# Edge passes of graph layers 1 and 2: biases folded into the weights' last row, gates read from the product banks, one copy moved to VectorE

## The chip, the cores and the metric

The kernel runs on one core of a Trainium2 chip. The metric is the device time of one execution in microseconds (us); lower is better. Four compute engines take part, each with an instruction queue of its own that is worked strictly in order: TensorE (PE, matrix products and transposes, results in PSUM banks), VectorE (DVE), ScalarE (ACT), GpSimd (POOL, which here only issues gathers and scatters). SyncE (SP) issues the plain transfers. They meet at semaphores.

## What is computed

Four graph layers over 50,000 nodes of 128 features and 25,000 edges sorted by destination. Each layer reads the nodes' features `x`, forms something for each edge from the rows of its source and its destination, sums it by destination, updates the nodes and normalizes each row. The change touches the part of layers 1 and 2 that works on the edges. In the reference, cut to that:

```python
# layer 1
Bx = x @ WB + bB
Cx = x @ WC + bC
Ax = x @ WA + bA
m = Bx[row] + Cx[col] + (edge_attr @ WE + bE)
m = jax.nn.sigmoid(m) * Ax[row]
agg = jax.ops.segment_sum(m, col, num_segments=x.shape[0])
return jax.nn.relu(agg + (x @ Wres + bres))
# layer 2
Q = (x @ Wq + bq).reshape(n, HEADS, DK)
K = (x @ Wk + bk).reshape(n, HEADS, DK)
V = (x @ Wv + bv).reshape(n, HEADS, DK)
scores = jnp.sum(Q[tgt] * K[src], axis=-1) / math.sqrt(DK)
```

Between layers the driver adds `x` and normalizes the row, so each row that layers 1 and 2 read has the sum zero over its 128 features; the edge attributes have no such property.

## The kernel before

**Tiles and steps.** Edges and nodes are worked in tiles of 125 rows, four tiles (`G = 4`) to a step. An edge pass (`edge_pass(l)`) has 50 steps for the 25,000 edges. In layer 1 it carries beside it 100 steps of `LoneNodes1`, which gives every node the update that it has without an edge: two such steps for each edge step. Layer 2's pass has no lone steps.

**One edge step of layer 1.** POOL gathers the four tiles of source rows `xs` (L704). SP loads the destination rows `xd` and the edge attributes `ea`; DVE spreads `xd` along runs of equal destination (L863). PE turns the three into the banks `ps_s`, `ps_d`, `ps_e` (L733, L739, L745). ACT copies `ps_s` to `xsT` (L797) and `ps_e` to `eaT` (L800), DVE copies `ps_d` to `xdT` (L891). PE multiplies (L766, L767, L768): for each tile 256 columns of `ps_h`, of which the first 128 are the gate's argument and the last 128 `Ax`. There are two banks `ps_h`, two tiles in each. DVE adds the bias row `brow` to both halves on the way to SBUF (`raise1`, L914), ACT takes the sigmoid of the first half (`use`, L817), DVE multiplies it with the second into `keep` (`use1`, L920). The banks are free for the next step when `raise1` is done.

**One lone step.** PE turns the node rows (L2154, bank `ps_t`), ACT copies them to `xT` (L2169), PE writes the bias into `ps_y` as a product of a row of ones (L2161, one matrix product of 512 columns) and adds four products of 128 columns (L2163). DVE forms max(ps_y, 0) + x (L2379, `total`), then statistics, mean and variance (L2056, L2070), reciprocal (L2093) and offset (L2103); ACT takes the root (L2086) and scales the four tiles (L2115). There is one bank `ps_y`: PE may begin the next lone product when DVE has finished `total`. Sigmoid and root lie in different tables of ACT, so each edge step holds two table loads.

**One edge step of layer 2.** PE writes the three biases as one product of 384 columns (L770), then 256 columns for K and V from `xsT` (L771) and 128 for Q from `xdT` (L772), for each of four tiles, each with a bank `ps_h` of its own. ACT copies V to `keep` and Q to `t1` (L819, L820), DVE multiplies K and Q (L928) and reduces (L895 to L973). PE may write a bank again when DVE has multiplied from it.

**What sets the order.** `pipeline` writes one program for each engine: at tick t it calls each stage with the step t minus its lag. On PE a tick of layer 1 is: the transposes of step t, the products of step t-1, then twice a lone transpose and a lone product; on PE in layer 2 the products stand ahead of the transposes. On ACT: `evac` (the copies), `use`, then twice the lone stages. On DVE: `gather_columns` (L480, the indices for the gather that POOL waits for), `spread_rows`, `raise1` (lag 3), `evac` (lag 2), `use1` (lag 4), then twice the lone stages. Ticks 0 to 19 and the last ones are written out, those between are a loop of ten ticks.

Of the kernel before, what the change touches and what calls it, by code (L numbers as in the profile page):

```python
# [164 lines left out]
class Builder:  # L165
# [361 lines left out]
    def edge_pass(self, l, keep=None, S=None, SS=None, ends=None, mk=None, nm=None, spread=False):  # L527
# [11 lines left out]
        fill, self.filled = not self.filled, True  # L539
        Z = NT // ESTEPS  # L540
        first = lambda st: st.j * -G + (T - G) if spread else st.j * G
        n_got = 16 * G if spread else 32 * G
        with ExitStack() as c2:
# [6 lines left out]
            t1, t2 = sb(c2, "t1", [P, ER, G, D]), sb(c2, "t2", [P, ER, G, 2 * D if l == 1 else D])  # L550
# [27 lines left out]
            if l == 1:  # L578
# [4 lines left out]
                tr_e, ev_e, raised = sem(pre + "tr_e"), sem(pre + "ev_e"), sem(pre + "raised")  # L583
# [52 lines left out]
            if l == 1:  # L636
                W += [(we[:], a["L1_gnn_WE"]), (brow[:, D:2 * D], rows_of(a["L1_gnn_bA"], 128))]
                W += [(lone.w[:], a["L1_gnn_Wres"]), (lone.bias[:], rows_of(a["L1_gnn_bres"], 1))]
                W += [(b3[:, k, :], rows_of(a["L1_gnn_b" + n], 128)) for k, n in enumerate("BCE")]
            if l == 2:  # L640
                W += [(brow[:, k * D:k * D + D], rows_of(a["L2_gnn_b" + n], 128)) for k, n in enumerate("kvq")]
            with ExitStack() as c3:
# [68 lines left out]
                def _(pe):  # L711
# [36 lines left out]
                    def products(st):  # L748
# [42 lines left out]
                def _(act):  # L791
                    A = nc.scalar

                    def evac(st):
                        st.freed(act, prod, ER, per)
                        st.ready(act, tr_s)
                        A.copy(xsT[:, st.slot(ER)], ps_s[:, :, 0:P]).then_inc(ev_s, 1)  # L797
                        if l == 1:
                            st.ready(act, tr_e)
                            A.copy(eaT[:, st.slot(ER)], ps_e[:, :, 0:P]).then_inc(ev_e, 1)  # L800

                    def use(st):
# [7 lines left out]
                        for k, m, h in units(st):  # L810
                            tiles = bass.ds(first(st) + k, m)
                            act.wait_ge(raised if l == 1 else prod, st.j * per + k // m + 1)
# [3 lines left out]
                            if l == 1:  # L816
                                i = A.activation(t1[:, slot, k:k + m, :], t2[:, slot, k:k + m, 0:D], ACT.Sigmoid)  # L817
# [18 lines left out]
                    else:  # L836
                        pipeline(act, ESTEPS, EU, [(0, evac), (2 if l == 1 else 1, use)], beside)

                @block.vector
                def _(dve):  # L840
                    V, ch = nc.vector, Chain(dve, own)

# [23 lines left out]
                    for j in range(XR):  # L866
                        gather_columns(Step(0, j, EU))
                    dve.wait_ge(weights, 16 * len(W))
# [11 lines left out]
                    if l == 1:  # L880
                        ch(V.tensor_tensor(b3[:, 0, :], b3[:, 0, :], b3[:, 1, :], ALU.add))
                        ch(V.tensor_tensor(brow[:, 0:D], b3[:, 0, :], b3[:, 2, :], ALU.add))
                    if l != 1:
# [4 lines left out]
                    def evac(st):  # L888
                        st.freed(dve, prod, ER, per)
                        st.ready(dve, tr_d)  # L890
                        V.tensor_copy(xdT[:, st.slot(ER)], ps_d[:, :, 0:P]).then_inc(ev_d, 1)  # L891
# [17 lines left out]
                    def raise1(st):  # L909
                        slot = st.slot(ER)  # L910
                        st.freed(dve, vec_done, ER, nv)
                        for k, m, h in units(st):
                            dve.wait_ge(prod, st.j * per + k // m + 1)
                            V.tensor_tensor(t2[:, slot, k:k + m, :], h, over_tiles(brow[0:P], m), ALU.add).then_inc(raised, 1)  # L914
# [63 lines left out]
                    if l != 0:  # L978
                        stages += [(3, raise1)] * (l == 1) + [(2, evac), (4 if l == 1 else 3, (use0, use1, use2, use3)[l])]
# [1140 lines left out]
class LoneNodes:  # L2120
# [4 lines left out]
    def __init__(self, b, ctx, pre, l):  # L2125
        self.b = b
# [416 lines left out]
```

## Time and profile before

| | us |
|---|---|
| median of 3 runs | 4891.99 (4885.12 to 4903.9) |
| the profiled execution | 4880.93 |
| its span, first to last instruction | 4879.2 |
| layer 1's edge pass, within the span | about 1125 to 1683 |
| layer 2's edge pass, within the span | about 2025 to 2417 |

| engine | busy us | share of the span |
|---|---|---|
| PE, matrix products | 3712.1 | 76% |
| DVE | 3288.6 | 67% |
| ACT | 2608.9 | 53% |
| POOL | 2454.2 | 50% |

A busy share is an average over stages with different limits, so the profile is read here stage by stage. Times in the views count from the span's start. In a row of the timeline stand the start, the duration, the engine, the line, the operation, what it writes and reads, how many instructions are merged in the row, and in brackets how long the engine was idle ahead of it and for what it waited. A duration runs to the end of the write; the next instruction of the same engine can start a little earlier, so the work of a queue is summed from start to start.

### The profile page before, as it was taken

To read this page: it belongs to the slowest core of one execution; us is meant where nothing else is said; L and a number is where in the kernel's file an instruction comes from. 1 tells how busy PE (TensorE), PEld (TensorE's weight loads), DVE (VectorE), ACT (ScalarE), POOL (GpSimd) and SP (SyncE) were. 2 spreads that over 40 slices of the span, in tenths; PEclk is the share of its full clock that TensorE was granted. 3 is DMA by queue.
4 is the path that set the end of the run, shared out by engine and by line. 5 is a ranking of instruction groups with operands and counts; after the bars stand their busy time and mean duration, and the time that the engine had idled before them with its cause. 6 is when DMAs were issued, how large, how long until landed. Compare 5 with 4: busy or idle time off the path is not lost. (4 is left out here: it accounts for less than half of the span.)

```text
span 4879.2 us, 86910 instructions
## 1 busy us (share of the span) xinstructions
PE 3712.1 (76%) x18778; PEld 2707.9 (55%) x18778; DVE 3288.6 (67%) x14129; ACT 2608.9 (53%) x7379; POOL 2454.2 (50%) x2036
## 2 busy tenths in 40 slices
PE   4777747866999866388655279999995899975997
PEld 3666546645777644266543167777773566652443
DVE  5777777765777676266665268888884555568875
ACT  4676756764888743122200057777774666661222
POOL 6888824774444277666468600000002878751655
PEclk9898979988999976699955589999997888887998
DMA  4666634545666565222111223333322555541332
GB/s 137 186 184 182 181 93 130 147 116 140 198 190 190 164 177 159 66 72 69 41 25 30 60 72 90 89 88 88 87 67 64 139 153 148 149 123 50 93 90 65
DMA packets 400598, 559.68 MB, mean 115 GB/s; under 512 B 167859, under 2 KB 184457, under 8 KB 400168
## 3 DMA queue, kind: packets, MB, share of 16 engines
q1 hardware_dynamic: 237120, 439.40, 30.8%
q0 software_dynamic: 161040, 115.30, 10.4%
q14 instruction: 349, 2.86, 0.2%
q8 instruction: 81, 1.33, 0.1%
q10 hardware_dynamic: 2008, 0.78, 0.1%
HBM read 285.65 MB, written 283.18 MB: 117 GB/s over the span
## 5 line engine op out<-in xcount | busy, mean ns | idle before, releaser
L704 POOL DMA_INDIRECT e_xs<-x_after,e_ixs x600 | 731.4, 1219 | 1429.4 <-DVE e_ixd L480 963.9
L490 POOL DMA_INDIRECT x_after<-m_u_o,m_pcols x400 | 478.7, 1197 | 331.5 <-issue 325.3
L1896 PE MATMUL n_ps_v<-n_w,n_hid 128*125 128x128 f32 x3200 | 376.0, 276 | 34.8 <-ACT n_hid L1926 34.8
L1896 PEld LDWEIGHTS n_ps_v<-n_w,n_hid 128*125 128x125 f32 x3200 | 356.9, 188 | 59.2 <-ACT n_hid L1926 59.2
L1926 ACT ACTIVATE n_hid<-n_ps_f,n_b 128x500 f32<-128x500 f32 x400 | 271.0, 678 | 207.5 <-PE n_ps_f L1890 204.7
L490 POOL DMA_INDIRECT out_x<-m_u_o,m_pcols x200 | 239.5, 1198 | 270.5 <-issue 175.4
L1890 PE MATMUL n_ps_f<-n_hT,n_wg 128*128 128x500 f32 x800 | 352.0, 583 | 0.0
L2115 ACT ACTIVATE e_lone_o<-e_lone_o,e_lone_lnnb,e_lone_lnrs 125x128 f32<-125x128 f32 x800 | 326.5, 480 | 0.0
L797 ACT COPY e_xsT<-e_ps_s 128x500 f32<-128x500 f32 x200 | 112.6, 563 | 387.0 <-PE e_ps_s L733 358.1
L490 POOL DMA_INDIRECT agg<-m_o,m_pcols x200 | 244.0, 1220 | 133.3 <-issue 131.7
L704 POOL DMA_INDIRECT e_xs<-in_x,e_ixs x200 | 249.9, 1249 | 65.7 <-issue 59.1
L704 POOL DMA_INDIRECT e_xd<-in_x,e_ixd x200 | 248.7, 1244 | 61.0 <-issue 58.9
L704 POOL DMA_INDIRECT e_xd<-x_after,e_ixd x200 | 241.8, 1209 | 61.0 <-issue 60.0
L1890 PEld LDWEIGHTS n_ps_f<-n_hT,n_wg 128*128 128x128 f32 x800 | 144.4, 191 | 137.5 <-issue 137.5
L770 PE MATMUL e_ps_h<-e_brow,e 128*125 128x384 f32 x400 | 167.6, 501 | 57.1 <-DVE e_t L928 56.2
L2056 DVE BATCH_NORM_STATS2 e_lone_lnbn<-e_lone_o 125x6 f32<-125x128 f32 x800 | 174.3, 280 | 50.1 <-ACT e_lone_o L2396 44.3
L774 PE MATMUL e_ps_h<-ws,e_xsT 128*125 128x408 f32 x400 | 202.8, 600 | 0.0
L733 PE MATMUL e_ps_s<-ident,e_xs 125*128 125x125 f32 x600 | 106.6, 307 | 123.3 <-DMA e_xd<-x_after,e_ixd 88.0
L891 DVE COPY e_xdT<-e_ps_d 128x500 f32<-128x500 f32 x150 | 101.2, 674 | 145.9 <-PE e_ps_d L739 145.5
L2276 PE MATMUL e_lone_ps_c<-center,e_lone_xT 128*125 128x256 f32 x800 | 194.8, 387 | 1.7 <-DVE e_lone_x L2216 0.9
L1120 ACT COPY m_fT<-m_ps_f 128x500 f32<-128x500 f32 x50 | 28.8, 576 | 274.6 <-PE m_ps_f L1102 274.6
L863 DVE SCALAR_TENSOR_TENSOR e_xd<-e_xd,same_next 125x128 f32<-125x128 f32 x398 | 140.1, 352 | 47.1 <-issue 12.1
(424 smaller groups left out, 10850.3 us busy)
## 6 DMA issues: line engine op xcount, KB each, us to landing
e_lone_x<-x_after SPq DMA_DIRECT2D x200, 224.0 KB
xd_rows<-e_xd SPq DMA_DIRECT2D x150, 224.0 KB
m_x<-xd_rows SPq DMA_DIRECT2D x150, 224.0 KB
e_lone_x<-in_x SPq DMA_DIRECT2D x100, 224.0 KB
agg<-e_blank SPq DMA_DIRECT2D x50, 448.0 KB
x_after<-e_lone_x SPq DMA_DIRECT2D x100, 224.0 KB
sums<-m_ro SPq DMA_DIRECT2D x100, 224.0 KB
y_rows<-m_u_o SPq DMA_DIRECT2D x100, 224.0 KB
```

What stands on the lines that cost most here:

```text
L490: self.nc.gpsimd.indirect_dma_start(dst, bass.IndirectOffsetOnAxis(cols[:, slot, k:k + 1], 0), ro[:, slot, k, :], None, bounds_check=N_NOD ...
L704: nc.gpsimd.indirect_dma_start(rows[:, slot, k, :], None, x_in, bass.IndirectOffsetOnAxis(ix[:, slot, k:k + 1], 0)).then_inc(got[slot], 16)
L770: mm(o[:, 0:3 * D], self.e0[:], brow[:], start=True, stop=False, **kw)
L774: mm(o[:, 0:408], src_t, ws[:], start=True, stop=False, **kw)
L797: A.copy(xsT[:, st.slot(ER)], ps_s[:, :, 0:P]).then_inc(ev_s, 1)
L863: V.scalar_tensor_tensor(out=xd[:, slot, k, :], in0=behind, scalar=self.same_next[:, bass.ds(first(st) + k, 1)], in1=xd[:, slot, k, :], op ...
L1890: mm(ps_f[f][:], wg[:, f * D:f * D + D], hT[:, st.slot(2)], start=True, stop=True).then_inc(f1, 1)
L1896: i = mm(ps_v[st.slot(2)][0:P, k, :], hid[:, st.slot(2), f, k, :], w2[:, f, :], start=False, stop=(k == G - 1 and f == F - 1), **kw)
L1926: nc.scalar.activation(hid[:, st.slot(2), f], ps_f[f][:], ACT.Relu, bias=b1[:, f:f + 1]).then_inc(relu, 1)
L2056: i = self.b.nc.vector.bn_stats(self.bn[:, st.slot(LR), k, :], x[:, k, :])
L2115: i = self.b.nc.scalar.activation(out[:, k, :], x[:, k, :], ACT.Identity, bias=self.nb[:, slot, k:k + 1], scale=self.rs[:, slot, k:k + 1])
L2276: i = self.b.nc.tensor.matmul(self.core.tile(st, k), self.xT[:, st.slot(2), k, :], self.b.center0[:], start=True, stop=True)
```

## The change

In layers 1 and 2 the bias is no longer a product of its own. `fold` takes row 127 of each weight matrix (loaded once more, to all partitions, as `low`) from all other rows and puts the bias into row 127; the transposed features get ones in row 127, which are set once (`memset`) and then left alone, since the copies out of PSUM write 127 rows. Because each row of features has the sum zero, feature 127 is minus the sum of the others, and the product is the same. In layer 1 this is done for WB, WA (`ws`) and Wres (the lone nodes), and all biases of the gate are added into the row of WB; WC and WE stay whole. In layer 2 it is done for all three.

With the bias in the products, `raise1` goes away: ACT takes the sigmoid straight from the bank, DVE's `use1` reads the second half from the bank, and the bank is free for PE when `use1` is done. The lags of ACT's `use` and DVE's `use1` fall by one. The copy of `ps_e` to `eaT` moves from ACT to DVE.

```diff
-            t1, t2 = sb(c2, "t1", [P, ER, G, D]), sb(c2, "t2", [P, ER, G, 2 * D if l == 1 else D])
+            if folds:
+                low, ones_set = sb(c2, "low", [128, 3 * D]), sem(pre + "ones_set")
+            t1, t2 = sb(c2, "t1", [P, ER, G, D]), sb(c2, "t2", [P, ER, G, D])
...
+                W += [(low[:, k * D:k * D + D], rows_of(a["L2_gnn_W" + n][TOP, :], 128)) for k, n in enumerate("kvq")]
+            if l == 1:
+                W += [(low[:, k * D:k * D + D], rows_of(a["L1_gnn_W" + n][TOP, :], 128)) for k, n in enumerate(("B", "A", "res"))]
...
                             if l == 1 and k % 2 == 0 and st.has(1):
-                                pe.wait_ge(raised, (st.j - 1) * per + k // 2 + 1)
+                                pe.wait_ge(vec_done, (st.j - 1) * per + k // 2 + 1)
...
                             if l == 2:
-                                mm(o[:, 0:3 * D], self.e0[:], brow[:], start=True, stop=False, **kw)
-                                mm(o[:, 0:2 * D], src_t, ws[:, 0:2 * D], start=False, stop=False, **kw)
+                                mm(o[:, 0:2 * D], src_t, ws[:, 0:2 * D], start=True, stop=False, **kw)
                                 i = mm(o[:, 2 * D:3 * D], dst_t, wd[:], start=False, stop=True, **kw)
...
-                        A.copy(xsT[:, st.slot(ER)], ps_s[:, :, 0:P]).then_inc(ev_s, 1)
-                        if l == 1:
-                            st.ready(act, tr_e)
-                            A.copy(eaT[:, st.slot(ER)], ps_e[:, :, 0:P]).then_inc(ev_e, 1)
+                        rows = TOP if folds else 128
+                        A.copy(xsT[0:rows, st.slot(ER)], ps_s[0:rows, :, 0:P]).then_inc(ev_s, 1)
...
-                            act.wait_ge(raised if l == 1 else prod, st.j * per + k // m + 1)
+                            act.wait_ge(prod, st.j * per + k // m + 1)
...
-                                i = A.activation(t1[:, slot, k:k + m, :], t2[:, slot, k:k + m, 0:D], ACT.Sigmoid)
+                                i = A.activation(t1[:, slot, k:k + m, :], h[:, :, 0:D], ACT.Sigmoid)
...
-                        pipeline(act, ESTEPS, EU, [(0, evac), (2 if l == 1 else 1, use)], beside)
+                        pipeline(act, ESTEPS, EU, [(0, evac), (1, use)], beside)
...
+                    def fold(bias, to, k, n):
+                        lows = low[:, k * D:k * D + n]
+                        ch(V.scalar_tensor_tensor(out=lows, in0=bias, scalar=ident[:, TOP:D], in1=lows, op0=ALU.mult, op1=ALU.subtract))
+                        ch(V.tensor_tensor(to, to, lows, ALU.add))
...
+                        if l == 1:
+                            st.ready(dve, tr_e)
+                            V.tensor_copy(eaT[:, st.slot(ER)], ps_e[:, :, 0:P]).then_inc(ev_e, 1)
...
-                            V.tensor_tensor(keep[:, bass.ds(first(st) + k, m), :], t2[:, slot, k:k + m, D:2 * D], t1[:, slot, k:k + m, :],
+                            V.tensor_tensor(keep[:, bass.ds(first(st) + k, m), :], h[:, :, D:2 * D], t1[:, slot, k:k + m, :],
...
-                        stages += [(3, raise1)] * (l == 1) + [(2, evac), (4 if l == 1 else 3, (use0, use1, use2, use3)[l])]
+                        stages += [(2, evac), (3, (use0, use1, use2, use3)[l])]
...
-        mm(self.ps_y[0:P], b.ones[0:1, :], over_tiles(self.bias[0:1, :]), start=True, stop=False, **kw)
+        if not self.folded:
+            mm(self.ps_y[0:P], b.ones[0:1, :], over_tiles(self.bias[0:1, :]), start=True, stop=False, **kw)
```

The queue of PE in layer 1, from the last product of an edge step over the two lone steps to the first transposes of the next edge step, before:

```order
L768 MATMUL e_ps_h<-e_we,e_eaT 125x128
L2154 MATMUL e_lone_ps_t<-ident,e_lone_x 128x125 x4
L2161 MATMUL e_lone_ps_y<-e_lone_bias,ones 125x512
L2163 MATMUL e_lone_ps_y<-e_lone_w,e_lone_xT 125x128 x4
L2154 MATMUL e_lone_ps_t<-ident,e_lone_x 128x125 x4
L2161 MATMUL e_lone_ps_y<-e_lone_bias,ones 125x512
L2163 MATMUL e_lone_ps_y<-e_lone_w,e_lone_xT 125x128 x4
L733 MATMUL e_ps_s<-ident,e_xs 128x125 x4
```

The same place of PE's queue with the change:

```order
L774 MATMUL e_ps_h<-e_we,e_eaT 125x128
L2172 MATMUL e_lone_ps_t<-ident,e_lone_x 128x125 x4
L2182 MATMUL e_lone_ps_y<-e_lone_w,e_lone_xT 125x128 x4
L2172 MATMUL e_lone_ps_t<-ident,e_lone_x 128x125 x4
L2182 MATMUL e_lone_ps_y<-e_lone_w,e_lone_xT 125x128 x4
L739 MATMUL e_ps_s<-ident,e_xs 128x125 x4
```

The two products of 512 columns are gone, nothing else moved.

The queue of DVE in layer 1, from the index copy of one tick to the first `total` (L2379 before, L2399 with the change), before:

```order
L480 COPY e_ixs<-src_i 125x4
L863 SCALAR_TENSOR_TENSOR e_xd<-e_xd,same_next 125x128 x4
L914 TENSOR_TENSOR e_t<-e_ps_h,e_brow 125x512 x2
L891 COPY e_xdT<-e_ps_d 128x500
L920 TENSOR_TENSOR keep<-e_t 125x256 x2
L2379 SCALAR_TENSOR_TENSOR e_lone_o<-e_lone_ps_y,e_lone_x 125x512
```

The same place of DVE's queue with the change:

```order
L480 COPY e_ixs<-src_i 125x4
L875 SCALAR_TENSOR_TENSOR e_xd<-e_xd,same_next 125x128 x4
L912 COPY e_xdT<-e_ps_d 128x500
L915 COPY e_eaT<-e_ps_e 128x500
L937 TENSOR_TENSOR keep<-e_ps_h,e_t 125x256 x2
L2399 SCALAR_TENSOR_TENSOR e_lone_o<-e_lone_ps_y,e_lone_x 125x512
```

Two instructions of 512 elements went, one copy of 500 came, and the product with the gate now belongs to the step just multiplied instead of the one ahead of it.

The queue of ACT in layer 1, from the copy of the source rows to the first lone copy, before, with the semaphores that each waits for (semaphore numbers are used again, so layer 1's `raised` is printed as e0_go, its `prod` of the changed kernel as g_equal, and `vec_done` as g_upper and g_turned):

```order
L797 COPY e_xsT<-e_ps_s 128x500 [waits g_consts,g_first]
L800 COPY e_eaT<-e_ps_e 128x500 [waits e0_own]
L817 ACT_TABLE_LOAD [waits e0_go]
L817 ACTIVATE e_t<-e_t 125x256 [waits g_upper]
L817 ACTIVATE e_t<-e_t 125x256 [waits e0_go]
L2169 COPY e_lone_xT<-e_lone_ps_t 128x500 [waits e0_spooled2,e0_spooled0]
```

The same place of ACT's queue with the change:

```order
L805 COPY e_xsT<-e_ps_s 127x500 [waits g_loaded,g_equal]
L822 ACT_TABLE_LOAD [waits g_equal]
L822 ACTIVATE e_t<-e_ps_h 125x256 [waits g_turned]
L822 ACTIVATE e_t<-e_ps_h 125x256 [waits g_equal]
L2189 COPY e_lone_xT<-e_lone_ps_t 127x500 [waits e0_spooled2,e0_spooled0]
```

One copy left this queue, and the table load that waited for DVE's `raise1` of two steps back now waits for PE's products of one step back.

## Rows read from the trace of the kernel before

**Rows 1.** Windows: stretch; busy PE, PEld, DVE, ACT, POOL; PEclk; DMA share; GB/s.

```profile
1300.00:1400.00 100.00, 95.05 (x607) 74.96 (x606) 77.22 (x304) 85.20 (x176) 45.97 (x38) 0.98 0.67 194
2200.00:2300.00 100.00, 84.38 (x429) 63.78 (x429) 61.31 (x203) 25.58 (x119) 64.44 (x54) 1.00 0.27 72
400.00:420.00 20.00, 15.29 (x80) 13.01 (x80) 16.95 (x70) 13.81 (x53) 16.04 (x14) 0.91 0.75 211
2480.00:2500.00 20.00, 16.32 (x69) 13.98 (x68) 16.20 (x48) 3.13 (x6) 16.04 (x14) 0.50 0.14 30
```

**Rows 2.** Timeline of PE in one step of layer 1's edge pass.

```profile
1408.63 0.59 PE L733 MATMUL e_ps_s<-ident,e_xs 125*128 125x125 f32 x4
...
1409.91 0.60 PE L766 MATMUL e_ps_h<-e_ws,e_xsT 128*125 128x256 f32 x2
...
1413.39 0.59 PE L2154 MATMUL e_lone_ps_t<-ident,e_lone_x 125*128 125x125 f32 x4
...
1413.91 1.12 PE L2161 MATMUL e_lone_ps_y<-e_lone_bias,ones 1*125 1x512 f32 x2
...
1414.96 1.14 PE L2163 MATMUL e_lone_ps_y<-e_lone_w,e_lone_xT 128*125 128x128 f32 x8
...
1416.97 1.09 PE L2161 MATMUL e_lone_ps_y<-e_lone_bias,ones 1*125 1x512 f32 x2 [0.45 <-DVE e_lone_o L2379]
...
1418.96 0.59 PE L733 MATMUL e_ps_s<-ident,e_xs 125*128 125x125 f32 x4
```

**Rows 3.** Timeline of DVE in one step of layer 1's edge pass.

```profile
1402.86 1.28 DVE L914 TENSOR_TENSOR e_t<-e_ps_h,e_brow 125x512 f32<-125x512 f32 x2
...
1404.06 0.67 DVE L891 COPY e_xdT<-e_ps_d 128x500 f32<-128x500 f32 x1
...
1404.64 0.75 DVE L920 TENSOR_TENSOR keep<-e_t 125x256 f32 x2
...
1405.80 0.69 DVE L2379 SCALAR_TENSOR_TENSOR e_lone_o<-e_lone_ps_y,e_lone_x 125x512 f32<-125x512 f32 x1 [0.41 <-PE e_lone_ps_y L2163]
...
1408.83 0.69 DVE L2379 SCALAR_TENSOR_TENSOR e_lone_o<-e_lone_ps_y,e_lone_x 125x512 f32<-125x512 f32 x1 [0.73 <-PE e_lone_ps_y L2163]
```

**Rows 4.** Timeline of ACT in the same stretch of layer 1.

```profile
1410.28 0.57 ACT L800 COPY e_eaT<-e_ps_e 128x500 f32<-128x500 f32 x1
...
1410.87 1.28 ACT L817 ACT_TABLE_LOAD   x1
...
1414.02 0.58 ACT L2169 COPY e_lone_xT<-e_lone_ps_t 128x500 f32<-128x500 f32 x1 [1.13 <-PE e_lone_ps_t L2154]
```

**Rows 5.** Timeline of PE: first transposes of layer 1's steps 1 and 49.

```profile
1147.02 1.04 PE L733 MATMUL e_ps_s<-ident,e_xs 125*128 125x125 f32 x4
...
1657.97 0.59 PE L733 MATMUL e_ps_s<-ident,e_xs 125*128 125x125 f32 x4
```

**Rows 6.** Timeline at the start of layer 1's pass: last bias load and first use.

```profile
1129.09 0.43 SPq L649 DMA_DIRECT2D e_b<-in_L_gnn_bE  x1
...
1132.65 0.29 DVE L881 TENSOR_TENSOR e_b<-e_b 128x128 f32<-128x128 f32 x1 [7.04 <-DMA e_b<-in_L_gnn_bE]
```

**Rows 7.** Timeline of one step of layer 2's edge pass: PE, and POOL's gathers.

```profile
2253.32 0.91 PE L770 MATMUL e_ps_h<-e_brow,e 128*125 128x384 f32 x2 [3.19 <-DVE e_t L928]
...
2257.22 1.21 POOL L704 DMA_INDIRECT e_xs<-x_after,e_ixs  x1 [0.30 <-issue]
...
2258.61 0.59 PE L733 MATMUL e_ps_s<-ident,e_xs 125*128 125x125 f32 x4
...
2260.59 0.91 PE L770 MATMUL e_ps_h<-e_brow,e 128*125 128x384 f32 x2 [0.97 <-DVE e_t L928]
```

**Rows 8.** Timeline of layer 2: POOL's first gather, PE's first transposes of step 49.

```profile
2026.33 1.24 POOL L704 DMA_INDIRECT e_xs<-x_after,e_ixs  x1 [4.88 <-DVE e_ixs L480]
...
2406.69 0.59 PE L733 MATMUL e_ps_s<-ident,e_xs 125*128 125x125 f32 x4
```

**Rows 9.** DMA view, 2080 to 2400: issues, median us from issue to landing.

```profile
e_xs<-x_after,e_ixs POOLq DMA_INDIRECT x171, 3.4
```

More of the change, by code:

```diff
@@ L539, in edge_pass @@
         fill, self.filled = not self.filled, True
+        folds, TOP = l in (1, 2), D - 1
         Z = NT // ESTEPS
@@ L637, in edge_pass @@
                 W += [(we[:], a["L1_gnn_WE"]), (brow[:, D:2 * D], rows_of(a["L1_gnn_bA"], 128))]
-                W += [(lone.w[:], a["L1_gnn_Wres"]), (lone.bias[:], rows_of(a["L1_gnn_bres"], 1))]
+                W += [(lone.w[:], a["L1_gnn_Wres"]), (lone.bias[:], rows_of(a["L1_gnn_bres"], 128))]
                 W += [(b3[:, k, :], rows_of(a["L1_gnn_b" + n], 128)) for k, n in enumerate("BCE")]
@@ L796, in evac @@
                         st.ready(act, tr_s)
-                        A.copy(xsT[:, st.slot(ER)], ps_s[:, :, 0:P]).then_inc(ev_s, 1)
-                        if l == 1:
-                            st.ready(act, tr_e)
-                            A.copy(eaT[:, st.slot(ER)], ps_e[:, :, 0:P]).then_inc(ev_e, 1)
+                        if folds and st.peeled and st.j == 0:
+                            act.wait_ge(ones_set, 1)
+                        rows = TOP if folds else 128
+                        A.copy(xsT[0:rows, st.slot(ER)], ps_s[0:rows, :, 0:P]).then_inc(ev_s, 1)
                     def use(st):
@@ L867, in _ @@
                         gather_columns(Step(0, j, EU))
+                    if folds:
+                        ch(*[V.memset(t[:], 1.0) for t in ((xsT, lone.xT) if l == 1 else (xsT, xdT))])
+                        V.memset(t1[:, 0, 0, 0:1], 0.0).then_inc(ones_set, 1)
                     dve.wait_ge(weights, 16 * len(W))
@@ L882, in _ @@
                         ch(V.tensor_tensor(brow[:, 0:D], b3[:, 0, :], b3[:, 2, :], ALU.add))
+                        fold(brow[:], ws[:], 0, 2 * D)
+                        fold(lone.bias[:], lone.w[:], 2, D)
+                    if l == 2:
+                        fold(brow[:, 0:2 * D], ws[:, 0:2 * D], 0, 2 * D)
+                        fold(brow[:, 2 * D:3 * D], wd[:], 2, D)
                     if l != 1:
@@ L890, in evac @@
                         st.ready(dve, tr_d)
-                        V.tensor_copy(xdT[:, st.slot(ER)], ps_d[:, :, 0:P]).then_inc(ev_d, 1)
+                        rows = TOP if folds and l == 2 else 128
+                        V.tensor_copy(xdT[0:rows, st.slot(ER)], ps_d[0:rows, :, 0:P]).then_inc(ev_d, 1)
+                        if l == 1:
+                            st.ready(dve, tr_e)
+                            V.tensor_copy(eaT[:, st.slot(ER)], ps_e[:, :, 0:P]).then_inc(ev_e, 1)
                     def heads16(st):
@@ L907, in use0 @@
                         heads16(st)
[L909 to L914, printed above, removed]
                     def use1(st):
@@ L2160, in product @@
         st.freed(pe, self.held, 1)
-        mm(self.ps_y[0:P], b.ones[0:1, :], over_tiles(self.bias[0:1, :]), start=True, stop=False, **kw)
+        if not self.folded:
+            mm(self.ps_y[0:P], b.ones[0:1, :], over_tiles(self.bias[0:1, :]), start=True, stop=False, **kw)
         for k in range(G):
-            i = mm(self.ps_y[0:P, k, :], self.xT[:, st.slot(2), k, :], self.w[:], start=False, stop=(k == G - 1), **kw)
+            i = mm(self.ps_y[0:P, k, :], self.xT[:, st.slot(2), k, :], self.w[:], start=(self.folded and k == 0), stop=(k == G - 1), **kw)
         i.then_inc(self.mm, 1)
@@ L2168, in evac @@
         st.freed(act, self.mm, 2)
-        self.b.nc.scalar.copy(self.xT[:, st.slot(2)], self.ps_t[:, :, 0:P]).then_inc(self.ev, 1)
+        rows = D - 1 if self.folded else 128
+        self.b.nc.scalar.copy(self.xT[0:rows, st.slot(2)], self.ps_t[0:rows, :, 0:P]).then_inc(self.ev, 1)
     def stats(self, dve, st):
@@ L2371, in __init__ @@
     def __init__(self, b, ctx, pre):
-        LoneNodes.__init__(self, b, ctx, pre, 1)
+        LoneNodes.__init__(self, b, ctx, pre, 1, folded=True)
         self.x_read = self.held
-        self.w, self.bias = b.sb(ctx, pre + "w", [D, D]), b.sb(ctx, pre + "bias", [1, D])
+        self.w, self.bias = b.sb(ctx, pre + "w", [D, D]), b.sb(ctx, pre + "bias", [128, D])
     def total(self, dve, st):
```

6 lines of the change are left out of this document (3 added, 3 removed).

## The prediction

> **What bounds the kernel now.** I read the page's table of slices first, then the windows, then the timeline of one step in each pass, because the average over the span mixes stages. Only two stages are touched, layer 1's and layer 2's edge pass.
>
> Layer 1. The windows [rows 1] show PE busy 95.05 of 100 us at a granted clock of 0.98, ACT 85.20, DVE 77.22, DMA at a share of 0.67. The timeline shows why: a step is strictly periodic, from the transposes at 1408.63 to those at 1418.96, that is 10.33 us [rows 2], and PE has one wait in it, 0.45 us ahead of the second bias product, for DVE's `total`. DVE waits twice for PE, 0.41 and 0.73 us [rows 3], ACT once for 1.13 [rows 4]. PE is the bound and the two others follow closely.
>
> Layer 2. PE is busy 84 of 100 us, POOL 64 [rows 1]. The step is a ring, not an engine: products from 2253.32 to 2258.61 (5.29 us), then two transposes, DVE's copy of `ps_d`, DVE's first multiplication, and the next products at 2260.59, in all 7.27 us [rows 7]. POOL has slack: a gather takes 1.21 us and its queue 0.30 more [rows 7], 1.51 each, so 6.04 for the four of a step.
>
> **Layer 1, part by part.** PE loses two products of 512 columns. The first runs from 1413.91 to 1414.96, 1.05 us [rows 2]; the second is the same form, so 2.1 together. What is left is 8.2 us a step, the 0.45 wait still in it: `total` must still be done before the second lone product, and the time from one lone product to the next shortens only by the bias product itself.
>
> DVE works 10.33 less its two waits, 9.19 us a step. It loses the two of `raise1`, 1.20 from start to start (1402.86 to 1404.06), and gains the copy of `ps_e`, the form of the copy of `ps_d`: 0.58 from start to start (1404.06 to 1404.64) [rows 3]. `use1` now reads one operand from PSUM, which no row shows at this width. The pair with both operands in SBUF takes 0.75. The additions of `raise1`, PSUM and twice as wide, take 0.60 each, so the pair could not take over 1.20, and hardly less than now; between +0 and +0.45 I take +0.04, since a read from PSUM of 512 elements at 0.60 leaves little for a fixed surcharge over 0.75 for two of 256. Sum: 9.19 - 1.20 + 0.58 + 0.04 = 8.61 us.
>
> The Trainium skill, "Perfetto Trace Analysis", section Optimizing Scalar/DVE Operations, puts VectorE's fixed cost per instruction at about 60 ns for SBUF and 125 for PSUM, which speaks against this part of the change: by it the pair would cost 0.13 more a step, and the pass some 4 us more than by my 0.04.
>
> ACT is busy 85.20% of 10.33, 8.80 us, and loses the copy of 0.57 [rows 1, 4]: 8.23. So the engine that sets the step becomes DVE at 8.61, with ACT 0.4 and PE 0.4 behind.
>
> Do the new waits fit into 8.61? What stands behind ACT's table load is the gate, the lone copy and all lone work, and the table load now waits for the first bank of products. Count from the step's first transposes. Products start at 1.28 and end at 4.76 [rows 2]; the first bank is written at about 3.2, the second at 5.0. Table load and two gates take 1410.87 to 1412.89 (1414.02 less the 1.13 of idling), 2.02 us [rows 4]. ACT can then be through at 5.2 to 5.4, and its lone copy of 0.58 at 6.0. PE wants that copy for its second lone transposes at 4.76 + 0.52 + about 1.0 = 6.3. It fits by 0.3. The bank is free for PE after `use1`, about 6.5, wanted at 8.61 + 1.28. The copy of `ps_e` is done one DVE copy later than that of `ps_d`, some 3 us before the next products. Nothing of this closes a loop longer than 8.61, but all three engines end within 5% of each other.
>
> Sum for layer 1: the transposes of steps 1 and 49 are 510.95 us apart [rows 5], 48 steps of 10.33 and 15 us over at the loop's branches. I keep the 15 (DVE had 1.14 of idling a step to make up with, now none: up to 6 more). 48 x 1.72 = 82. At the start three more loads of weights (issue 0.43 each) and four dependent small DVE instructions (0.29 for one of 128 columns) stand ahead of the first transposes; the memsets lie in the 7.04 us in which DVE waits for biases anyway [rows 6]. At the end one table load with two gates (2.02) less. Together 0, within 3 either way. **Layer 1: -82 us**, bounds -72 to -87.
>
> **Layer 2, part by part.** Of the 768 columns of a tile 384 go, half of 5.29: 2.65 us. The ring falls to 4.62 us, below POOL's 6.04, so POOL becomes the bound. Does POOL run without a gap? The index copy for gather t stands in DVE's queue behind the work on steps t-2 and t-3, so it comes after the transposes of t-3, when POOL still has two gathers of four to do. In layer 0's pass POOL is busy 16.04 of 20 us, which is 1.21 of 1.51: no gap at all [rows 1]. So 200 gathers x 1.51 = 302 from 2026.33 [rows 8], landing 3.4 - 1.2 = 2.2 later [rows 9]: the transposes of step 49 at 2330.5 instead of 2406.69 [rows 8], 76 us earlier. Off that 4 us (0 to 8) for the start, where PE is at half clock, and for the two branches; on it 1 (0 to 2.6) for shorter last products. **Layer 2: -73 us**, bounds -66 to -79. Its added loads and `fold` end before the first gather lands.
>
> Together -155: 4880.93 becomes 4726 in the terms of the profiled execution. The median of the runs shown lies 11 us above it, so I predict 4737.
>
> **Rivals.**
>
> *A second bound in layer 1.* Either ACT meets unfinished products and idles about 1 us a step, or DMA tops out. A step moves 194 GB/s x 10.33 us = 2.0 MB; at 8.61 that is 233 GB/s at a share of 0.80, and the highest row here is 211 at 0.75 [rows 1]. At 211 the step is 9.5 us, the gain 40: 4892 - 40 - 73 = 4779. For it: nothing here runs as fast. Against: at 211 the stage was at POOL's pace, not DMA's, and no engine in layer 1's step waits for a transfer. Chance 0.17.
>
> *The clock in layer 2.* PE will idle in each step. In rows 1 the granted clock is 0.91 with PE busy 15.29 of 20 us, and 0.50 throughout in a stretch with PE busy 16.32 of 20 at that clock, about 40% of the work at full clock; here it would be 3.5 of 6.04, 58%. At half clock (1.2 GHz) the ring is 4.62 + 2.65 + 0.9 (transposes of 1.04 against 0.59, [rows 5]) = 8.2. If half of the steps run so, the mean is 6.4, the gain 73 - 18 = 55, time 4755; if all do, layer 2 loses 46 and the time is 4856. Against: at the lower clock PE would be busy without a pause and the ring has 1.4 us to make up with. Chance 0.10 for the part, 0.02 for the whole. The Trainium skill, "TensorE: Matmul & The Clock Gate", section HAM oscillation, says that pauses between bursts drop the clock to half and each burst then starts slow; by that rule it would be the case of all steps, and the row of 0.91, in a stage that pauses too, agrees with only a part.
>
> *Slower than before: the clock in layer 1.* If the new waits broke up PE's work there, 8.2 us a step become 16.4. With a share f of steps at half clock the pass takes 8.61 + 7.8f a step, and eats up the 73 us of layer 2 from f = 0.41; with half of them 4892 - 73 + 48 x (12.5 - 10.33) = 4923. Against: PE would be busy 8.2 of 8.61, and 84% kept the clock at 1.00 [rows 1]. Chance 0.03.
>
> *The change doesn't reach POOL's pace in layer 2*, since index copies come late: half of the 73 is lost, 4774. Chance 0.06.
>
> **How the numbers follow.** Forecast 0.60, its own range 4720 to 4755. The rivals take 0.38; 0.02 is left for what I don't see. The range to 4782 takes in the second bound, the late copies and a part of the clock case, and starts at 4718, all bounds at their best. A measurement of this kernel can tell about 0.5% (24 us) from no change. Faster by more: 0.94; within: 0.02; slower: 0.04.
>
> **What the profile after would show.** Layer 1: a step of 8.6 us with DVE without waits for PE, PE idling 0.3 to 0.4 more; no bias products; a wait of ACT's table load for products under 0.2 us. If the step is over 9.2 and ACT waits for products, or DVE for a transfer, it is the first rival. Layer 2: gathers 1.51 us apart without gaps, PE's transposes waiting for a transfer, step 6.04; a clock under 0.9 with gaps in POOL's row would be the second. Wrong altogether would be a changed time anywhere outside the two passes.

## The result, and the profile after

| | us |
|---|---|
| median of 6 runs, before | 4891.4 (4885.12 to 4913.38) |
| median of 6 runs, changed | 4717.03 (4713.15 to 4720.78) |
| ratio, with its 95% interval | 0.9639 (0.9619 to 0.966) |
| the profiled execution of the changed kernel | 4716.53, span 4714.8 |

The change is worth 174 us, 3.6%. The direction and the two stages were forecast; the size was not: 4737 was predicted, and 4717.03 lies one microsecond below the bottom of the stated range (4718). Fast runs are compared with fast runs: the one slow run, 4886.53 us at a granted clock of 0.849, was of the kernel with the lone bias kept and is used for nothing.

Where the time went is read first from three landmarks on POOL, which both traces have: the first gather of layer 1, the first gather of layer 2, and the first scatter of layer 2's message pass. The kernel before, timeline of POOL (layer 2's first gather is in [rows 8], 2026.33):

```profile
1126.32 1.24 POOL L704 DMA_INDIRECT e_xs<-x_after,e_ixs  x1 [4.34 <-DVE e_ixs L480]
...
2468.69 1.33 POOL L490 DMA_INDIRECT agg<-m_o,m_pcols  x1 [72.65 <-issue]
```

The changed kernel, the same three:

```profile
1128.16 1.24 POOL L710 DMA_INDIRECT e_xs<-x_after,e_ixs  x1 [4.35 <-DVE e_ixs L480]
...
1930.97 1.24 POOL L710 DMA_INDIRECT e_xs<-x_after,e_ixs  x1 [4.87 <-DVE e_ixs L480]
...
2298.32 1.33 POOL L490 DMA_INDIRECT agg<-m_o,m_pcols  x1 [61.82 <-issue]
```

From the first mark to the second it was 900.01 us and is 802.81: layer 1 gave **97.2** (forecast 82). From the second to the third it was 442.36 and is 367.35: layer 2 gave **75.0** (forecast 73). Ahead of the first mark and behind the third the two traces differ by 1.8 and 6.0 us the other way, in stages that the change does not touch. Differences of this size come without a cause in the code: in nine kernels that are the same up to the first mark it lies anywhere from 1123.8 to 1133.0. Together it is 164.4 between the spans of the two profiled executions. The medians differ by 174, because the median before lay 12 us above the span of its profiled execution and the changed one lies only 2 above: more on that below.

The windows of the changed kernel: stretch; busy PE, PEld, DVE, ACT, POOL; PEclk; DMA share; GB/s. The first row is the stretch of [rows 1] in layer 1; the second is in layer 1's written-out ticks; the last is in layer 2, which is over earlier now.

```profile
1300.00:1400.00 100.00, 86.02 (x668) 81.11 (x667) 82.04 (x346) 92.63 (x190) 53.44 (x44) 0.98 0.79 230
...
1206.00:1281.00 75.00, 70.86 (x548) 65.32 (x547) 66.50 (x283) 74.48 (x154) 44.29 (x37) 1.00 0.85 249
...
2100.00:2120.00 20.00, 14.53 (x81) 12.21 (x82) 14.72 (x50) 7.38 (x35) 16.04 (x14) 0.91 0.30 81
```

In layer 1 PE fell from 95 to 86 of 100 us, and **ACT** rose to 93; in the written-out ticks ACT is busy 74.48 of 75.00, so there it is the bound, without a gap. In layer 2 POOL is busy 16.04 of 20, the figure that in [rows 1] stood for gathers without a gap.

One step of layer 1 in the written-out ticks. The changed kernel, timeline of ACT:

```profile
1241.62 0.55 ACT L2189 COPY e_lone_xT<-e_lone_ps_t 127x500 f32<-127x500 f32 x1
1242.08 0.30 ACT L2103 ACTIVATE e_lone_lnsd<-e_lone_lnmv,eps 125x4 f32<-125x4 f32 x1
1242.28 1.63 ACT L2132 ACTIVATE e_lone_o<-e_lone_o,e_lone_lnnb,e_lone_lnrs 125x128 f32<-125x128 f32 x4
1243.82 0.55 ACT L805 COPY e_xsT<-e_ps_s 127x500 f32<-127x500 f32 x1
1244.39 1.28 ACT L822 ACT_TABLE_LOAD   x1
1245.68 0.66 ACT L822 ACTIVATE e_t<-e_ps_h 125x256 f32<-125x256 f32 x2
1246.23 0.58 ACT L2189 COPY e_lone_xT<-e_lone_ps_t 127x500 f32<-127x500 f32 x1
1246.83 1.28 ACT L2103 ACT_TABLE_LOAD   x1
...
1249.86 0.55 ACT L2189 COPY e_lone_xT<-e_lone_ps_t 127x500 f32<-127x500 f32 x1
```

From one second lone copy to the next, 1241.62 to 1249.86, it is 8.24 us, and no row has a wait. DVE and PE of the same ticks do wait, for ACT:

```profile
1242.90 0.16 DVE L480 COPY e_ixs<-src_i 125x4 int32<-125x4 int32 x1
1242.98 1.51 DVE L875 SCALAR_TENSOR_TENSOR e_xd<-e_xd,same_next 125x128 f32<-125x128 f32 x4
1244.41 0.67 DVE L912 COPY e_xdT<-e_ps_d 128x500 f32<-128x500 f32 x1
...
1246.10 0.76 DVE L937 TENSOR_TENSOR keep<-e_ps_h,e_t 125x256 f32<-125x256 f32 x2 [0.43 <-ACT e_t L822]
```

```profile
1246.95 0.62 PE L2172 MATMUL e_lone_ps_t<-ident,e_lone_x 125*128 125x125 f32 x4 [0.43 <-ACT e_lone_xT L2189]
...
1248.55 0.59 PE L739 MATMUL e_ps_s<-ident,e_xs 125*128 125x125 f32 x4
```

Now a step in the loop of ten ticks. DVE's timeline of the changed kernel:

```profile
1301.42 0.17 DVE L480 COPY e_ixs<-src_i 125x4 int32 x1
1301.86 0.35 DVE L875 SCALAR_TENSOR_TENSOR e_xd<-e_xd,same_next 125x128 f32<-125x128 f32 x1 [0.27 <-issue]
1302.38 1.32 DVE L875 SCALAR_TENSOR_TENSOR e_xd<-e_xd,same_next 125x128 f32<-125x128 f32 x3 [0.17 <-DVE e_xd L875]
1303.62 0.67 DVE L912 COPY e_xdT<-e_ps_d 128x500 f32<-128x500 f32 x1
...
1304.79 0.75 DVE L937 TENSOR_TENSOR keep<-e_ps_h,e_t 125x256 f32 x2
1305.45 0.68 DVE L2399 SCALAR_TENSOR_TENSOR e_lone_o<-e_lone_ps_y,e_lone_x 125x512 f32<-125x512 f32 x1
```

From the index copy to the copy of `ps_d` it takes 2.20 us here (1301.42 to 1303.62) against 1.51 in the written-out ticks (1242.90 to 1244.41). The work is the same; here stand gaps ended by "issue", that is, by nothing that the profile shows. I read them as DVE working out addresses from the loop's register; the profile does not list such work. That they belong to the loop is shown by the kernel of an experiment below, in which this pass has no loop. Its DVE, at a place that lay in the loop:

```profile
1383.08 0.16 DVE L483 COPY e_ixs<-src_i 125x4 int32<-125x4 int32 x1
...
1384.58 0.67 DVE L915 COPY e_xdT<-e_ps_d 128x500 f32<-128x500 f32 x1
```

It takes 1.50 again. In the changed kernel PE pays for the gaps (its timeline, the same stretch), with a wait for DVE's `total` where the wait of the written-out ticks for ACT was:

```profile
1306.28 1.11 PE L2182 MATMUL e_lone_ps_y<-e_lone_w,e_lone_xT 128*125 128x128 f32 x8 [0.99 <-DVE e_lone_o L2399]
1307.23 0.59 PE L739 MATMUL e_ps_s<-ident,e_xs 125*128 125x125 f32 x4
...
1315.71 0.59 PE L739 MATMUL e_ps_s<-ident,e_xs 125*128 125x125 f32 x4
```

So layer 1 has two paces: but for the first few, the steps up to the 18th take 8.25 us each (ACT's); those of the loop, away from its branches, take 8.39 to 8.91, on average 8.61 (DVE's). Before, PE set 10.33 or 10.34 in both. The transposes of steps 1 and 49, and in layer 2 those of steps 0 and 49:

```profile
1149.40 1.04 PE L739 MATMUL e_ps_s<-ident,e_xs 125*128 125x125 f32 x4
...
1566.57 0.59 PE L739 MATMUL e_ps_s<-ident,e_xs 125*128 125x125 f32 x4
...
1944.78 1.07 PE L739 MATMUL e_ps_s<-ident,e_xs 125*128 125x125 f32 x4 [21.23 <-DMA e_xs<-x_after,e_ixs]
...
2238.65 0.65 PE L739 MATMUL e_ps_s<-ident,e_xs 125*128 125x125 f32 x4 [1.01 <-DMA e_xs<-x_after,e_ixs]
```

Layer 1: 417.17 us against 510.95 [rows 5], 93.8 less. Layer 2: 293.87 for 49 steps, 6.00 each, and the last transposes wait for a gather, as they would behind a POOL that sets the pace. Who waits for whom in layer 2 (waits view, 1950 to 2240):

```profile
PE e_ps_h L776 <- DVE e_t L945: 52.7, 48, 1.5
POOL e_xs L710 <- issue: 50.9, 167, 0.3
...
PE e_ps_s L739 <- DMA e_xs<-x_after,e_ixs: 32.4, 34, 1.9
...
POOL e_xs L710 <- DVE e_ixs L480: 6.3, 15, 2.1
```

POOL waits for its index copies only 6.3 us in all of the pass; nearly all the rest of its idling is the 0.3 us between two gathers.

The steps of layer 2 are not all alike. Behind the pass's start the granted clock falls to 0.50 nine more times for 3 to 4 us, from 2114 to 2117 for one, every fourth or fifth step. Such a step takes 6.3 to 6.8 us and the next one mostly 5.5 to 5.9, so the mean stays at POOL's 6.00.

### The profile page after: what moved, and what is told of

Its sections match the earlier page's. It is cut to its first block and busy times, and to the rows that moved or that the text cites. A ratio compares the mean times of both kernels' runs of the same rounds, so it can differ in the third digit from the quotient of the medians.

```text
span 4714.8 us, 85632 instructions
## 1 busy us (share of the span) xinstructions
PE 3486.5 (74%) x18178; PEld 2608.4 (55%) x18178; DVE 3258.6 (69%) x14093; ACT 2576.5 (55%) x7329; POOL 2449.4 (52%) x2036
## 5 line engine op out<-in xcount | busy, mean ns | idle before, releaser
L805 ACT COPY e_xsT<-e_ps_s 128x500 f32<-128x500 f32 (+1 forms) x200 | 112.7, 563 | 314.6 <-PE e_ps_s L739 283.3
L776 PE MATMUL e_ps_h<-e_ws,e_xsT 128*125 128x256 f32 x400 | 136.6, 426 | 54.7 <-DVE e_t L945 53.8
L739 PEld LDWEIGHTS e_ps_s<-ident,e_xs 125*128 125x128 f32 x600 | 78.6, 160 | 174.3 <-issue 121.2
```

What stands on the lines that cost most here:

```text
L739: i = nc.tensor.transpose(ps_s[:, k, 0:P], xs[:, xslot, k, :], ident[0:P, 0:P])
L776: mm(o[:, 0:2 * D], src_t, ws[:, 0:2 * D], start=True, stop=False, **kw)
```

## The experiments

The theory after the result (A): layer 1 is now set by ACT (8.24 us) in the written-out ticks and by DVE (8.61) in the loop, PE being close behind; in layer 1 the prediction missed because it took the loop's DVE for all 50 steps and kept the branches whole. The rivals (B): DVE sets it everywhere, or the later steps are slow for some other reason; or only PE's products counted and the rest of the change is worth nothing. For layer 2: POOL sets the pace, or the ring of PE, DVE and ACT does. Ratios are to the kernel before on the same chip; its median there was 4892.22 us for the first four experiments and 4914.91 for the last four, and its runs scatter from 4883 to 4922. So a part's worth is read from the steps of the traces first.

**Layer 1's part alone.** Layer 2 keeps its bias products:

```diff
-        folds, TOP = l in (1, 2), D - 1
+        folds, TOP = l == 1, D - 1
...
-                                mm(o[:, 0:2 * D], src_t, ws[:, 0:2 * D], start=True, stop=False, **kw)
+                                mm(o[:, 0:3 * D], self.e0[:], brow[:], start=True, stop=False, **kw)
+                                mm(o[:, 0:2 * D], src_t, ws[:, 0:2 * D], start=False, stop=False, **kw)
```

> Layer 1's edit alone; layer 2 keeps its bias products. If the two passes' gains simply add, layer 1's pass is as in the changed kernel (transposes of steps 1 to 49 in 417 us, against 511 before) and layer 2's as before (7.3 us a step): 4891 - 97 = 4794 us. If layer 2's gain hangs on layer 1's (clock or start), the time is nearer to 4717 or 4891 than that.

Measured: 4786.44 us (4785.75 to 4788.16), 0.9768 (0.974 to 0.9795), span 4785.0. Layer 1's steps 1 to 49 took 418.3 us, layer 2's steps 0 to 49 364.7 (7.3 to 7.4 each). The parts add: between the spans it is 94 us for layer 1 and 70 for layer 2, together the 164 of both. Between the medians it is 105 and 69; the 11 more for layer 1 are again the distance between the median before and its profiled execution.

**The copy of `ps_e` back on ACT.** Which engine sets the pace?

```diff
-                            st.ready(dve, tr_e)
-                            V.tensor_copy(eaT[:, st.slot(ER)], ps_e[:, :, 0:P]).then_inc(ev_e, 1)
...
                         A.copy(xsT[0:rows, st.slot(ER)], ps_s[0:rows, :, 0:P]).then_inc(ev_s, 1)
+                        if l == 1:
+                            st.ready(act, tr_e)
+                            A.copy(eaT[:, st.slot(ER)], ps_e[:, :, 0:P]).then_inc(ev_e, 1)
```

> The changed kernel with the copy of ps_e back on ACT. Theory A (ACT sets layer 1's step in the written-out ticks, DVE in the loop's): ACT needs 8.24 + 0.57 = 8.81 us in every step, so steps of 8.81 everywhere, 17 x 0.56 + 30 x 0.20 = +16 us, 4733. Theory B (DVE sets it everywhere, 8.61): DVE gets 0.58 shorter, the steps fall to 8.2 to 8.3, about -15, 4702.

Measured: 4725.22 us (4724.27 to 4726.57), 8 us slower than the changed kernel, not 15 faster. The steps show why. This kernel's PE, in the loop:

```profile
1321.48 0.59 PE L739 MATMUL e_ps_s<-ident,e_xs 125*128 125x125 f32 x4
...
1330.19 0.59 PE L739 MATMUL e_ps_s<-ident,e_xs 125*128 125x125 f32 x4
```

8.71 us a step, in the loop and in the written-out ticks alike, from the fifth on and away from the branches, the scatter between 8.39 and 8.91 gone: once ACT is the slowest everywhere there is one pace. Steps 1 to 49 took 428.2 us, 11 more than in the changed kernel, where A expected 16. B falls. A's step was 0.10 too high (8.81): the extra copy costs ACT 0.47 and not 0.57, because from the copy of `ps_s` to the next instruction it is 0.46 when that is another copy (1324.88 to 1325.34) and 0.57 when it is the table load (1243.82 to 1244.39 in the changed kernel). So moving this copy to DVE, worth 0.19 a step by the prediction's sums (8.80 for ACT with the copy, 8.61 for DVE without), is worth 0.47 a step in the written-out ticks but only 0.1 in the loop, since there DVE takes over at once.

**Layer 1's pass written out in full.** The changed kernel, and the kernel before, with no loop in this pass:

```diff
-    if total <= warm:
+    if total <= warm or FLAT[0]:
...
+            FLAT[0] = True
             self.edge_pass(1, keep, spread=True)
+            FLAT[0] = False
```

> The changed kernel with layer 1's edge pass written out in full (no loop of ten ticks). Theory A (the loop's ticks take 8.61 instead of 8.25 because DVE waits there for its registers, and each branch costs some us): all steps 8.25, no long intervals, steps 1 to 49 in 397 us instead of 417: 4697. Theory B (the later steps are slower for another reason, data, clock or DMA): steps stay at 8.6 from step 19 on, only the long intervals go: about -9, 4708. Theory C: straight code has to be fetched, and costs what the branches did: 4717 or more.

Measured: 4695.4 us (4690.63 to 4697.33), 0.9577 (0.9554 to 0.96), 21.6 us faster than the changed kernel. Its PE at a place that lay in the loop before:

```profile
1380.45 0.59 PE L742 MATMUL e_ps_s<-ident,e_xs 125*128 125x125 f32 x4
1388.69 0.59 PE L742 MATMUL e_ps_s<-ident,e_xs 125*128 125x125 f32 x4
1396.94 0.59 PE L742 MATMUL e_ps_s<-ident,e_xs 125*128 125x125 f32 x4
```

8.24 and 8.25; from step 5 on no interval of the pass is over 8.25, and steps 1 to 49 take 395.1 us (397 expected). Theory A holds to 2 us, and the straight code costs nothing that shows.

> The kernel before with layer 1's edge pass written out in full. PE sets the step at 10.33 us in written-out ticks and in the loop alike, so only the long intervals at the branches go, 15 us over: 4877. If the loop's overhead on DVE mattered here too, more than 15.

Measured: 4879.66 us (4871.47 to 4884.86), 0.9963 (0.9947 to 0.998), 12.6 us faster than before where 15 were expected; steps 1 to 49 took 500.2 us against 510.95. The steps are 10.33 or 10.34 all along, whether looped or not: as long as PE is the bound DVE's gaps cost nothing. That is what hid them from the prediction. What is left over, beside 0.8 at the pass's start, is four intervals of 11.12 to 11.21 us, in two pairs; the kernel before has such a pair too (11.74 and 11.03, at the loop's entry). The windows show the first pair of this kernel:

```profile
1310.00:1320.00 10.00, 9.56 (x65) 7.65 (x64) 7.80 (x32) 8.59 (x18) 4.84 (x5) 1.00 0.69 206
1320.00:1330.00 10.00, 10.00 (x53) 8.09 (x54) 6.81 (x30) 7.17 (x15) 3.97 (x4) 0.83 0.66 196
```

PE is busy without a pause, and the granted clock drops to the lower level (1.2 GHz) for a few us. In PE's timeline the eight lone products take 1.98 instead of 1.14 and four transposes 1.04 instead of 0.59, and the next group is back at 0.59:

```profile
1320.89 1.98 PE L2168 MATMUL e_lone_ps_y<-e_lone_w,e_lone_xT 128*125 128x128 f32 x8
1322.65 1.04 PE L736 MATMUL e_ps_s<-ident,e_xs 125*128 125x125 f32 x4
...
1328.28 0.59 PE L2159 MATMUL e_lone_ps_t<-ident,e_lone_x 125*128 125x125 f32 x4
```

**Only the lone nodes' bias folded.** The kernel before without PE's two products of 512 columns; `raise1`, the copy on ACT and the gate's path stay:

```diff
+                        ch(V.scalar_tensor_tensor(out=low[:], in0=lone.bias[:], scalar=ident[:, D - 1:D], in1=low[:], op0=ALU.mult, op1=ALU.subtract))
+                        ch(V.tensor_tensor(lone.w[:], lone.w[:], low[:], ALU.add))
...
-        mm(self.ps_y[0:P], b.ones[0:1, :], over_tiles(self.bias[0:1, :]), start=True, stop=False, **kw)
+        if not self.folded:
+            mm(self.ps_y[0:P], b.ones[0:1, :], over_tiles(self.bias[0:1, :]), start=True, stop=False, **kw)
```

> The kernel before with one part of the change: the lone nodes' bias folded into their weights, so that PE's two products of 512 columns go; raise1, the copy of ps_e on ACT and the gate's path stay. Three engines close together (theory A): PE would need 8.2 us, ACT 8.8 and DVE 8.67 in the written-out ticks and 9.19 in the loop, so steps of 8.8 and 9.2, 17 x 1.53 + 30 x 1.14 = 60 us gained: 4831. Theory B (PE alone counts, the other parts are worth nothing): all of layer 1's gain, 4794.

Measured: 4821.47 us (4813.16 to 4825.96), 0.9826 (0.9788 to 0.9864). Steps of 8.77 in the written-out ticks (8.60 in the first few), 9.01 to 9.34 in the loop, mean 9.13, against 8.8 and 9.2 expected; steps 1 to 49 in 443.2 us, 68 less than before, where 60 were expected. The spans of the profiled executions differ by 68 too; by the median before on this chip it would be 93. Theory A.

**The complement: only the lone nodes' bias not folded.** The changed kernel with

```diff
-        LoneNodes.__init__(self, b, ctx, pre, 1, folded=True)
+        LoneNodes.__init__(self, b, ctx, pre, 1)
```

> The changed kernel with the lone nodes' bias again a product of 512 columns, twice a step; the gates from the banks and the copy on DVE stay. Theory A: PE stays the bound of layer 1; its step is 10.33 less at most the wait of 0.45 for total, 9.9 to 10.3, so of layer 1's 97 us only 0 to 22 are left: 4792 to 4814. Theory B (the copy and the gates are worth something by themselves): half or more of layer 1's gain left, under 4770.

Measured: 4816.62 us (4813.83 to 4816.84 without the run named at the start), 0.981 (0.9763 to 0.9857), 3 us past the upper end of what A allowed. By the median before on this chip 98 us would be left, 23 more than layer 2's 75; the steps show no part of layer 1's gain left. They are 10.33 or 10.34, as before, though `raise1` is gone and the copy has moved; steps 1 to 49 took 510.9 us. The wait of 0.45 stays too (this kernel's PE):

```profile
1331.84 1.09 PE L2179 MATMUL e_lone_ps_y<-e_lone_bias,ones 1*125 1x512 f32 x2 [0.44 <-DVE e_lone_o L2398]
```

So of layer 1's 94 us from step 1 to step 49 the lone bias alone is worth 68, the gates and the copy alone 0, and both together 94: the second part is worth 26 us only once the first has moved the bound away from PE.

**Layer 2: is there slack in the ring?** The changed kernel with Q's bias again a product, 128 columns for each tile:

```diff
+                                mm(o[:, 2 * D:3 * D], self.e0[:], brow[:, 2 * D:3 * D], start=True, stop=False, **kw)
-                                mm(o[:, 0:2 * D], src_t, ws[:, 0:2 * D], start=True, stop=False, **kw)
+                                mm(o[:, 0:2 * D], src_t, ws[:, 0:2 * D], start=False, stop=False, **kw)
```

> The changed kernel with the bias of Q in layer 2 again a product, of 128 columns for each tile, 0.9 us more of PE's work a step. If POOL's gathers set layer 2's step (6.0 us) and the ring of products has 1.2 us of slack (its steps take 4.83 at the pass's start), nothing changes: 4717, within 5. If the ring sets the step, 49 x 0.9 = 44 us more, 4761. If the clock matters, more work per step could even make it faster.

Measured: 4721.99 us (4716.08 to 4723.7); its profiled span is 4714.4, that of the changed kernel 4714.8. At the start of the pass, where gathers have been made ahead and POOL does not count, the ring can be seen by itself. The changed kernel's PE, and then this one's:

```profile
1962.70 0.59 PE L739 MATMUL e_ps_s<-ident,e_xs 125*128 125x125 f32 x4
1967.53 0.59 PE L739 MATMUL e_ps_s<-ident,e_xs 125*128 125x125 f32 x4
```

```profile
1974.22 0.59 PE L739 MATMUL e_ps_s<-ident,e_xs 125*128 125x125 f32 x4
1979.93 0.59 PE L739 MATMUL e_ps_s<-ident,e_xs 125*128 125x125 f32 x4
```

4.83 against 5.71 us: the ring did get 0.88 longer, and the pass hardly did (steps 0 to 49 in 295.1 us against 293.9). POOL sets layer 2's pace; the last third of the fold there, Q's, is hidden. The clock differs between the two: from 2100 to 2200 PE was busy 79.37 us at a granted clock of 1.00 here, 71.06 us at 0.93 in the changed kernel. Both kernels keep POOL's pace, so this is not seen in the time.

**A version that beats both.** Every pipeline of up to 60 steps written out, not only layer 1's pass:

```diff
-    if total <= warm:
+    if total <= warm or total <= 60:
```

> The changed kernel with every pipeline of up to 60 steps written out (four edge passes and the message passes), not only layer 1's. Layer 1's part of it gave 22 us. Each loop has two to three long intervals of some 3 to 5 us; where an engine's own pace sets the pass (layers 0 and 3) they should go: 4695 - 25 = 4670. Rival: straight code is fetched more slowly than it runs, or POOL's pace hides the branches (layer 2, the message passes), so no gain over 4695.

Measured: 4671.67 us (4668.08 to 4675.78), 0.9519 (0.9491 to 0.9547): 45 us under the changed kernel, 4.8% under the kernel before. It is 24 us beyond the kernel with only layer 1's pass written out. Where they come from is shown only roughly. Layer 1's first gather starts 9.7 us earlier than there (1120.23 against 1129.94), but with unchanged code it lay from 1123.8 to 1133.0 in nine kernels, so between 4 and 13 us are layer 0's. Layer 2's pass, at POOL's pace, gained under 1 (366.90 from its first gather to the first scatter behind it, against 367.65). From the first scatter of the output to its last issue it is 394.19 against 405.18, but 400.60 in the kernel before and 402.93 in the changed one, with the same code.

## Why the prediction missed

The way from 4737 to 4717 has four parts: layer 1 gave 15 us more than forecast, layer 2 gave 2 more, the stages that the change does not touch took 8 more instead of nothing, and the 11 us added for the median were 0.5. The 8 us, which no step of the prediction covers, brought the time nearer to the forecast by luck. The bottom of the range, "all bounds at their best", is not their sum either: 4892 - 87 - 79 is 4726, and layer 1's 97 lie outside its own bound of 87. By the prediction's own steps:

- *PE loses 2.1 us a step in layer 1.* Right, and the kernel with the lone bias kept shows that all else hangs on it: with the two products kept a step takes 10.34.
- *DVE needs 8.61, and the pair of `use1` +0.04 for its bank operand.* Right for the loop: its steps average 8.61. The pair takes 0.75 us with one operand in the bank, as it did with both in SBUF [rows 3]. By an estimate from the surcharge that the Trainium skill states ("Perfetto Trace Analysis", section Optimizing Scalar/DVE Operations) it would have been 0.13 more; the trace doesn't agree for this instruction.
- *"So the engine that sets the step becomes DVE at 8.61"*, taken for all 48 steps. **This step failed.** Its 9.19 came from [rows 3], a step in the loop. In the written-out ticks DVE has none of the loop's gaps and needs 7.8 us (8.25 less its wait of 0.43), 0.8 less, so ACT's 8.23, which the prediction had worked out rightly in the sentence before, becomes the bound: 17 steps at 8.25 instead of 8.61 are 6 us. The kernel without a loop shows it: 8.25 everywhere.
- *"I keep the 15 at the branches"*, and a further loss of up to 6. Also mis-sized: they cost about 10. Of the 15, 1.1 was the pass's slow start and 2.1 the pair at the loop's entry, which a dip of the clock made (PEclk 0.83 from 1330 to 1340): in the kernel with the lone bias kept the entry costs 0.1, and the pair of 1.7 stands at the 24th step. In the changed kernel neither start nor entry costs over 0.2. The two intervals at each of the two later branches exceed the step by 4.5 and 5.7 us, as against 6.0 and 5.6 before. Together with the item before this is the 11 us by which the steps from 1 to 49 came out better (93.8 against 82). The rest of layer 1's 97 is 4.0 us at the end of the pass, half of it the table load with two gates that fell away as forecast, less 0.5 at its start.
- *The new waits fit; no second bound in ACT or DMA.* Right. DMA moved 249 GB/s at a share of 0.85 in the written-out ticks, far above the 211 that the rival took for a possible ceiling, and no engine of the step waited for it.
- *Layer 2: ring 4.62, POOL 6.04, -73 us.* Right: 4.83, 6.00, -75. The index copies were late for 6.3 us in all. The clock rival came in part and cost nothing: in windows of 20 us behind the first the granted clock was 0.91 to 1.00, about one step in five ran in part at the lower level, not half of them, and the slack that the prediction named took it up. PE was busy 71 of 100 us, not the 58% of its estimate. The prediction set against this a rule of the Trainium skill ("TensorE: Matmul & The Clock Gate", section HAM oscillation) and took it to mean all steps. That section's own case waits longer for each transfer than it works between them; PE here works longer than it pauses, and the trace shows most steps at the full level, so it does not agree with that reading of the rule.
- *"The median of the runs shown lies 11 us above it, so I predict 4737."* **The second failure**, and larger than any one term of layer 1's miss: it was carried over as if it were a constant. 4880.93 was one execution, faster than all 33 other runs of the kernel before that are on record (4883 to 4922); the 11 us were the distance of this one from the median of three. The changed kernel's median lies 0.5 above the time of its profiled execution. With 0.5 in place of 11 the same working gives 4726.

The distance does not go with the bound or with the kernel's form. Median against profiled time it is 8 us in each of the kernel before without its loop and the kernel with only the lone bias folded, and 6 in the one with Q's bias kept; in each of these the profiled execution was the fastest of its runs. With the lone bias kept, where PE is the bound as before, it is under 1. So it is for the most part a matter of which execution was profiled, from a kernel whose runs scatter.

What makes the runs of the kernel before scatter stays open. In 27 more runs of it the times follow the mean granted clock: 0.872 with 4883 and 4886, 0.863 to 0.867 with 4915 to 4922. The changed kernel's six runs have clocks from 0.861 to 0.865 and times within 8 us; four runs with layer 1's part alone lie within 2.4 us. Dips of the clock like the ones above, each of which costs time where PE has no slack, would fit, but all kept traces of this kernel and its form without the loop are of quick executions, and in which stage the time goes is not shown.

## What to carry to other kernels

Before an engine's time per step is used as the next bound, it has to be read in each form in which the code runs: DVE, which was not the bound, took 0.8 us a step longer in the loop than in straight code, and the time did not show it until the bound moved. A change that takes work from three engines is worth what the slowest allows: here the same edit (gates and copy) was worth 0 or 26 us, depending on whether PE's products were gone. And the distance between one profiled execution and a median is no term to carry over: forecast from the median, or leave it out and widen the range.

## What the runs showed of the hardware that was not expected

- With PE busy 9.55 of 10 us in the windows before it, the granted clock still fell to the lower level for some us and came back, twice in the pass of the kernel before without its loop; each time the step took 0.8 us longer, and the one after as well. Why is not shown. In the kernel with layer 1 written out, where PE is busy 364 of 385 us with short pauses in each step, all four windows of the pass have a clock of 1.00.
- Layer 1's 50 steps written out, for every engine, ran from step 5 on with no interval over the others: straight code cost nothing that shows, while each later branch of the loop of ten ticks cost 4.5 to 6 us. At the branch in the changed kernel DVE stands still for 3.57 us with nothing in the profile that it waits for, and PE, on another queue, waits for DVE:

```profile
1382.39 0.17 DVE L480 COPY e_ixs<-src_i 125x4 int32 x1 [3.57 <-issue]
...
1387.39 2.04 PE L2182 MATMUL e_lone_ps_y<-e_lone_w,e_lone_xT 128*125 128x128 f32 x8 [4.64 <-DVE e_lone_o L2399]
```

Part of this is the clock: behind the wait the eight products take 2.04 us and not 1.11. From the starts of the rows that follow, about 1.4 of the 4.5 us are due to the lower level (an estimate).

- A VectorE product with one operand in a bank and 256 elements took what it took from SBUF, 0.75 us for two.
